# Prologue order, low-rank sum and the residual of a fused attention-and-FFN kernel

### Which function is being tuned?

```python
def nvfp4_qdq(x, select_num):        # 16-wide blocks; the last select_num columns are kept
    D = x.shape[-1]
    s = jnp.maximum(jnp.max(jnp.abs(x)) / (448.0 * 6.0), 1e-12)
    xb = (x / s).reshape(x.shape[:-1] + (D // BLOCK, BLOCK))
    sb = jnp.clip(jnp.max(jnp.abs(xb), axis=-1, keepdims=True) / 6.0, 1e-12, 448.0)
    a = xb / sb
    q = jnp.sign(a) * FP4_LEVELS[jnp.digitize(jnp.abs(a), FP4_BOUNDS)]
    dq = (q * sb).reshape(x.shape) * s
    return jnp.where(jnp.arange(D) >= D - select_num, x, dq)

xn = _layernorm(x)                                        # x: (2, 1024, 512) f32
attn = jnp.einsum('bsk,nk->bsn', xn, weight * elem_mask)  # 512x512, mask in 32x32 blocks
x2 = xn.reshape(2048, 512)
xq = nvfp4_qdq(x2[:, up_reorder_index], 128)
wg = nvfp4_qdq(w_gate[:, up_reorder_index], 128)          # w_gate, w_up: (1376, 512)
wu = nvfp4_qdq(w_up[:, up_reorder_index], 128)
h = jax.nn.silu(xq @ wg.T) * (xq @ wu.T)
hq = nvfp4_qdq(h[:, down_reorder_index], 128)
wd = nvfp4_qdq(w_down[:, down_reorder_index], 128)        # w_down: (512, 1376)
ffn = hq @ wd.T * mlp_output_scale + x2 @ lr_A @ lr_B     # rank 64
return x + attn + ffn
```

### Which lines change?

- The first turns of weights and x share a ring of four PSUM banks in an interleaved order (`FIRST`), with the first chunk's eight weight tiles among the first eight x tiles. The maxima of the weights are taken per group of 3 or 4 tiles instead of per tile. x is normalised in place, and its maximum is taken in two halves, `x_max`, after the attention weight.
- TensorE accumulates the low-rank product and the turned, masked weight in one PSUM bank per 128 rows (`w1p`, banks 1 to 4); before, both were copied or added by ScalarE and VectorE. The masking moves from VectorE to GpSimd.
- ScalarE scales the attention product out of PSUM and SyncE stores it without x. Four GpSimd DMAs of 1 MB add x to out later.
- The load of w_down is issued later; its row maxima move from the first-chunk loop to the first gate and up pairs.

```diff
+    FIRST = [("w", j) for j in range(4)] + [("x", t) for t in range(4)]
+    FIRST += [(n, 4 + i) for i in range(4) for n in ("w", "x")] + [("w", j) for j in range(8, 12)]
+    FIRST += [("x", t) for t in range(8, NT)] + [("w", j) for j in range(12, NW)]
+    RING = (0, 5, 6, 7)
...
+        def group_of(j):
+            return [g for g, (j0, n, _) in enumerate(WG) if j0 <= j < j0 + n][0]
+
+        def ring(n, i):
+            return ps[:, RING[FIRST.index((n, i)) % len(RING)], :]
...
-            sp.dma_start(wd_raw, w_down.rearrange("(c p) f -> p c f", p=P)).then_inc(s_wdl, 16)
...
+            store_w(0)
             store_x(0)
-            store_w(0)
+            store_w(1)
             store_x(1)
-            store_w(1)
             store_w(2)
-            sp.wait_ge(s_wTg[0], 16 * KT)
+            sp.dma_start(wd_raw, w_down.rearrange("(c p) f -> p c f", p=P)).then_inc(s_wdl, 16)
             store_x(2)
             store_x(3)
...
-            overall(0, ax, gx)
+            nm = msum.shape[2]
+            pool.wait_ge(s_up, 16)
+            pool.wait_ge(s_wTs[0], 16)
+            pool.wait_ge(s_wTs[1], 16)
+            pool.wait_ge(s_wmax, 2)
+            gather_w(0)
+            pool.wait_ge(s_mask, 2)
+            aw_b = aw.rearrange("p c (b j) -> p (c b) j", j=MASK_BLOCK)
+            g.tensor_tensor(aw_b, aw_b, msum[:, 1, :].unsqueeze(2).broadcast_to([P, nm, MASK_BLOCK]),
+                            ALU.mult).then_inc(s_wm, 1)
+            overall(3, awg, gwg)
+            overall(4, awu, gwu)
             overall(1, aw1, gw1)
             overall(2, aos, gos)
-            pool.wait_ge(s_up, 16)
-            pool.wait_ge(s_wTs[0], 48)
-            gather_w(0)
-            overall(3, awg, gwg)
-            overall(4, awu, gwu)
-            pool.wait_ge(s_w1f, KT)
+            overall(0, ax, gx)
+            pool.wait_ge(s_w1f, 1)
             gather_x(0)
-            pool.wait_ge(s_wTs[1], 32)
+            for n in (2, 3, 4):
+                pool.wait_ge(s_wTs[n], 16)
+            pool.wait_ge(s_wmax, 4)
             gather_w(1)
-            pool.wait_ge(s_wTs[2], 16)
-            pool.wait_ge(s_wmax, NW)
+            pool.wait_ge(s_wTs[5], 16)
+            pool.wait_ge(s_wmax, 6)
             gather_w(2)
-            overall(5, awd, gwd)
...
+            overall(5, awd, gwd)
             for p in range(4):
                 pool.wait_ge(s_wds[p], 16 * wd_stores[p])
+            pool.wait_ge(s_wdm, KT)
             for f in range(FT):
                 gather(RD[:, f * D:(f + 1) * D], wdt_dram, dix[:, f:f + 1], s_wdg)
+            pool.wait_ge(a_st, 16 * NT)
+            for q in range(4):
+                rows = slice(q * T // 4, (q + 1) * T // 4)
+                g.dma_start(out.rearrange("a s d -> (a s) d")[rows, :], x_rows[rows, :],
+                            accum_op=ALU.add, max_dma_last_dim=4 * D).then_inc(s_xadd, 16)
             overall(6, ah, gh)
...
             pe.wait_ge(s_atc, 1)
+
+            def ring_free(i):
+
+                if i >= len(RING):
+                    n, j = FIRST[i - len(RING)]
+                    if n == "w":
+                        pe.wait_ge(s_wTc, j + 1)
+                    else:
+                        pe.wait_ge(n_lo, j + 1)
+
+            def first_turn(i):
+                n, j = FIRST[i]
+                ring_free(i)
+                if n == "w":
+                    g0, count, _ = WG[group_of(j)]
+                    if j == g0:
+                        pe.wait_ge(s_wl[group_of(j)], 16 * count)
+                    turn4(ring(n, j), w_raw[:, j, :]).then_inc(s_wT, 1)
+                else:
+                    pe.wait_ge(n_xs, j + 1)
+                    turn4(ring(n, j), x_raw[:, j, :]).then_inc(n_xT, 1)
+
+            for i in range(len(FIRST)):
+                if FIRST[i] == ("x", 13):
+                    pe.wait_ge(s_mask, 1)
+                    nc.tensor.matmul(ps[:, 1, 0:msum.shape[2]], ones32, msum[:, 0, :], start=True,
+                                     stop=True).then_inc(s_mb, 1)
+                first_turn(i)
+
+
+            pe.wait_ge(s_wm, 1)
             for k in range(KT):
-                nc.tensor.matmul(ps[:, k, :], lrat[:, k * P:(k + 1) * P], lrb, start=True, stop=True).then_inc(s_ab, 1)
-
-
-            def norm_T(t, p):
-                pe.wait_ge(n_xs, t + 1)
-                if positive(t - 1):
-                    pe.wait_ge(n_lo, t - 1)
-                turn4(ps[:, 5 + p, :], xs[p]).then_inc(n_xT, 1)
-            norm_T(0, 0)
-            norm_T(1, 1)
-            with pe.Fori(0, NT // 2 - 1) as i:
-                norm_T(2 * i + 2, 0)
-                norm_T(2 * i + 3, 1)
-
-
-            pe.wait_ge(s_ms, 1)
-            nc.tensor.matmul(ps[:, 7, 0:msum.shape[2]], ones32, msum[:, 0, :], start=True, stop=True).then_inc(s_mb, 1)
-
-            def w_first(j):
-
-                turn4(ps[:, 5 + j % 2, :], w_raw[:, j, :]).then_inc(s_wT, 1)
-            pe.wait_ge(s_wl[0], 16 * CJ[1])
-            pe.wait_ge(n_lo, NT)
-            for j in range(8):
-                if j >= 2:
-                    pe.wait_ge(s_wTc, j - 1)
-                w_first(j)
-            pe.wait_ge(s_wm, 1)
-            pe.wait_ge(s_abc, KT)
-            for k in range(KT):
+                nc.tensor.matmul(ps[:, 1 + k, :], lrat[:, k * P:(k + 1) * P], lrb, start=True, stop=False)
                 for c in range(KT):
-                    m = turn(ps[:, k, c * P:(c + 1) * P], aw[:, c, k * P:(k + 1) * P])
-                m.then_inc(s_wmT, 1)
-            for j in range(8, NW):
-                pe.wait_ge(s_wTc, j - 1)
-                if j in CJ:
-                    c = CJ.index(j)
-                    pe.wait_ge(s_wl[c], 32 * CT[c])
-                w_first(j)
+                    m = nc.tensor.matmul(ps[:, 1 + k, c * P:(c + 1) * P], aw[:, c, k * P:(k + 1) * P], ident[:, :],
+                                         start=False, stop=(c == KT - 1))
+            m.then_inc(s_w1f, 1)
...
+            J0 = CJ[1]
+            pe.wait_ge(s_wTc, NW)
+            pe.wait_ge(n_lo, NT)
+            w_turn(0, 0, 0)
+            w_turn(1, 1, 7)
             pe.wait_ge(s_w1l, 1)
             attn(0, 0)
-            J0 = CJ[1]
-            w_turn(0, 0, 0)
-            w_turn(1, 1, 7)
             attn(1, 1)
...
-            def norm_max(t, p):
-                v.wait_ge(n_xs, t + 1)
-                V.tensor_reduce(amx[:, bass.ds(t, 1)], xs[p], AX.X, ALU.max, apply_absolute_value=True).then_inc(n_mx, 1)
-
-            def norm_low(t, p):
+            def norm_low(t):
                 v.wait_ge(n_hi, t + 1)
-                V.scalar_tensor_tensor(out=xhalf(t, 1), in0=four(ps[:, 5 + p, :]), scalar=XS, in1=xhalf(t, 0),
+                V.scalar_tensor_tensor(out=xhalf(t, 1), in0=four(ring("x", t)), scalar=XS, in1=xhalf(t, 0),
                                        op0=ALU.mult, op1=ALU.subtract).then_inc(n_lo, 1)
+
+            def w_max(g):
+                j0, n, _ = WG[g]
+                v.wait_ge(s_wl[g], 16 * n)
+                V.tensor_reduce(wmx[:, g:g + 1], w_raw[:, j0:j0 + n, :].rearrange("p j d -> p (j d)"), AX.X, ALU.max,
+                                apply_absolute_value=True).then_inc(s_wmax, 1)
 
             for t in range(HALF):
                 last = stats(t)
             variance(0, last)
             scale_and_shift(0)
-            norm_max(0, 0)
-            for i in range(HALF // 2 - 1):
-                norm_max(2 * i + 1, 1)
-                stats(HALF + 2 * i)
-                norm_low(2 * i, 0)
-                norm_max(2 * i + 2, 0)
-                stats(HALF + 2 * i + 1)
-                norm_low(2 * i + 1, 1)
-            norm_max(HALF - 1, 1)
-            stats(NT - 2)
-            variance(1, stats(NT - 1))
-            norm_low(HALF - 2, 0)
+            w_max(0)
+            for t in range(HALF):
+                last = stats(HALF + t)
+                if t < HALF - 1:
+                    norm_low(t)
+            variance(1, last)
+            norm_low(HALF - 1)
             scale_and_shift(1)
-            norm_max(HALF, 0)
-            norm_low(HALF - 1, 1)
-            with v.Fori(HALF // 2, NT // 2 - 1) as i:
-                norm_max(2 * i + 1, 1)
-                norm_low(2 * i, 0)
-                norm_max(2 * i + 2, 0)
-                norm_low(2 * i + 1, 1)
-            norm_max(NT - 1, 1)
-
+            w_max(1)
+            w_max(2)
+            norm_low(8)
+            w_max(3)
+            norm_low(9)
+            norm_low(10)
+            w_max(4)
+            norm_low(11)
             v.wait_ge(s_aw, 32)
-            nm = msum.shape[2]
             V.tensor_reduce(msum[:, 0, :], mk.bitcast(I32).rearrange("p (b j) -> p b j", j=MASK_BLOCK), AX.X,
-                            ALU.add).then_inc(s_ms, 1)
-            norm_low(NT - 2, 0)
-            norm_low(NT - 1, 1)
-            v.wait_ge(n_mx, NT)
-            V.tensor_reduce(ax, amx[:, :], AX.X, ALU.max).then_inc(s_amax[0], 1)
```

(223 more changed lines are left out.)

77 lines of the change are left out of this document (12 added, 65 removed).

### Where does the old version spend its time?

The page is one execution under the profiler, slowest core; times in us unless marked ns, Lnnn a source line. Parts: engine busy times, 40 slices in busy tenths (PEclk is TensorE's granted clock), DMA queues, the critical chain, the costliest instruction groups (busy, mean ns, idle before and its releaser), DMA issues.

```text
span 558.9 us, 7773 instructions
## 1 busy us (share of the span) xinstructions
PE 483.2 (86%) x2558; PEld 263.8 (47%) x2558; DVE 416.2 (74%) x727; ACT 204.0 (37%) x348; POOL 131.9 (24%) x133
## 2 busy tenths in 40 slices
PE   5557479998999999999999897999926599999993
PEld 2335455564555555544554445666612144444441
DVE  2889948888877788747567657878479999999710
ACT  2665443443444444422232212232222444444420
POOL 6720161431133211161000000000001344444430
PEclk9999878999999999999999999999976699999998
DMA  8994779975000000042000000000002588888872
GB/s 262 386 384 154 276 232 382 363 275 208 23 21 19 23 16 0 1 140 68 0 0 0 0 1 0 2 0 1 1 0 52 105 128 138 132 140 136 133 129 38
DMA packets 72136, 61.02 MB, mean 109 GB/s; under 512 B 51408, under 2 KB 56528, under 8 KB 72112
## 3 DMA queue, kind: packets, MB, share of 16 engines
q1 hardware_dynamic: 64416, 37.90, 24.3%
q0 software_dynamic: 7696, 22.81, 15.9%
HBM read 27.99 MB, written 21.17 MB: 88 GB/s over the span
## 4 chain that ended last, share of the span: by engine, by line
PE 68%; DVE 15%; DMA 5%; ACT 4%; issue 4%; POOL 2%; SPq 1%; DVEq 0%; POOLq 0%; ACTq 0%
PE ps L502 20%; PE ps L504 20%; PE ps L503 20%; PE ps L493 7%; DMA RH<-in_L_attn_data_dram 2%; DVE RX L878 1%; DVE amx L874 1%; DMA gate_up_turned_dram<-RH 1%; DVE RW L848 1%; DMA RH<-gate_up_turned_dram,uix 1%; PE ps L599 1%; DVE ps L1259 1%; POOL RH L401 1%; DVE RH L1055 1%; ACT RH L1479 1%
## 5 line engine op out<-in xcount | busy, mean ns | idle before, releaser
L502 PE MATMUL ps<-RW,RX 128*128 128x512 f16 (+1 forms) x448 | 162.1, 362 | 0.6 <-DVE RH L1055 0.6
L503 PE MATMUL ps<-RW,RX 128*128 128x512 f16 (+1 forms) x448 | 162.0, 362 | 0.0
L504 PE MATMUL ps<-RW,RX 128*128 128x512 f16 (+1 forms) x448 | 162.0, 362 | 0.0
L502 PE MATMUL ps<-RD,RX 128*128 128x512 f16 x176 | 68.8, 391 | 21.5 <-DMA RX<-RX 21.1
L1055 DVE SCALAR_TENSOR_TENSOR RH<-ps,sc,RH 128x512 f32 (+2 forms) x48 | 32.6, 680 | 51.3 <-ACT RH L1479 51.3
L503 PE MATMUL ps<-RD,RX 128*128 128x512 f16 x176 | 68.7, 391 | 0.0
L504 PE MATMUL ps<-RD,RX 128*128 128x512 f16 x176 | 68.6, 390 | 0.0
L1479 ACT ACTIVATE RH<-ps,sc 128x512 f32 (+2 forms) x48 | 30.7, 641 | 99.1 <-PE ps L504 99.0
L504 PEld LDWEIGHTS ps<-RW,RX 128*128 128x128 f16 (+1 forms) x448 | 44.0, 98 | 44.8 <-issue 0.8
L502 PEld LDWEIGHTS ps<-RW,RX 128*128 128x128 f16 (+1 forms) x448 | 44.1, 98 | 41.7 <-DVE RH L1055 1.2
L503 PEld LDWEIGHTS ps<-RW,RX 128*128 128x128 f16 (+1 forms) x448 | 44.1, 98 | 40.9 <-issue 0.8
(11 more groups left out here) (145 smaller groups left out, 724.0 us busy)
## 6 DMA issues: line engine op xcount, KB each, us to landing
RH<-in_L_attn_data_dram SPq DMA_DIRECT2D x8, 512.0 KB, 10.7
x_turned_dram<-RX SPq DMA_DIRECT2D x16, 256.0 KB, 4.5
gate_up_turned_dram<-RH SPq DMA_DIRECT2D x4, 1024.0 KB, 5.9
out_dram<-RH SPq DMA_DIRECT2D x16, 256.0 KB, 4.1
out_dram<-RX POOLq DMA_DIRECT2D x16, 256.0 KB, 4.0
RD<-in_L_ffn_w_down_dram SPq DMA_DIRECT2D x1, 2752.0 KB, 16.2
gate_up_turned_dram<-RH SPq DMA_DIRECT2D x2, 768.0 KB, 8.4
w_down_turned_dram<-RW SPq DMA_DIRECT2D x6, 256.0 KB, 7.0
```

The lines of the kernel that those rows point to most:

```text
L502: nc.tensor.matmul(dst, lh, rh, start=first, stop=False)
L503: nc.tensor.matmul(dst, lh, rl, start=False, stop=False)
L504: return nc.tensor.matmul(dst, ll, rh, start=False, stop=last)
```

### How long did it take before?

| | |
|---|---|
| median of 3 runs | 560.52 us (558.97 to 563.49) |
| the profiled execution | 560.83 us, span 558.9 us |
| PE busy | 483.2 us, 86% |
| DVE busy | 416.2 us, 74% |
| ACT busy | 204.0 us, 37% |
| POOL busy | 131.9 us, 24% |

### What was expected?

The prediction took a chain through four engines to bound the kernel up to 83.5 us, then TensorE. With the loop start unchanged and about 5 us gained later, 560.5 less about 5 gave 555.5 us, range 541 to 566.

### Did it help?

Change in run time: +2.3%.

| | before | after |
|---|---|---|
| median | 560.45 us (558.97 to 563.49) | 573.33 us (571.25 to 576.33) |
| ratio | | 1.0227, 95% interval 1.0157 to 1.0297 |
| profiled execution, and its span | 560.83 us, 558.9 us | 571.52 us, 569.7 us |
| first attention product starts | 75.20 us | 91.59 us |
| first 16 turns of the first-chunk loop | 90.59 us | 100.93 us |

The kernel is 2.3% slower. The loop over the first chunk begins 10.3 us later; of that 1.7 us is regained by the time the last addition to out is issued.

A forecast was written before the change was run, and what follows sets the result against it.

The forecast's parts named there:

- That the earlier weight store starts nothing by itself: Prologue: first weight store moves from 61 us to about 35, rows some 25 us earlier, but attention products wait for w1.
- Turns through the four-bank ring end near 61 us: Prologue: the 38 turns end near 61 us, their banks freed behind VectorE with most of 13.4 us of weight maxima between.
- Low-rank product and turns take 6 us: TensorE after the ring's turns: building w1 takes about 6 us, to 67 us.
- From w1 to the first product 14.6 us: VectorE, 67 to 82 us: w1 maximum 2.3, x halves 4.6 each, scales 0.8, low half of w1 2.3 us.
- The loop begins where it did: First-chunk loop: the chain sums to 82 us, so its start stays within a microsecond of before, 81.54 us.
- The rival that was named: Before the loop: TensorE idles, loop begins at 90 us, 567 us in all; chance of slower by over 1% 0.21.
- Passes of 6.93 us, bound by TensorE: First passes of the first-chunk loop: VectorE loses 13 sums and 4 maxima, but passes keep their 6.93 us.
- 4 to 6 us gained at the end of the loop and after it: Last loop passes and start of next stage, where VectorE stands in the chain: shorter by some 4 to 6 us.
- The DMAs that add x to out cost nothing: Later stages: the added DMAs fall where the DMA queues have room; no time counted for them.

### Why was the prediction wrong?

The main cause of the measured outcome: w1, the summed attention weight, is built last in the changed prologue, and the attention products with which TensorE fills the first-chunk loop wait for it. Before, both halves of w1 were there at 70.9 us and the loop waited for the gathered weight rows, whose first turns ran at 81.5 us. The first product starts at 91.6 us instead of 75.2 us and the loop 10.3 us later. Three edits to the path to w1 (both maxima of x reduced earlier, a buffer of its own for one group of turned weights, the cast of the identity at the start) brought the loop back to 90.8 us, from 90.6 us before the change, and the kernel to 560.5 us, a ratio of 1.0009 (0.998 to 1.0039).

- **That the earlier weight store starts nothing by itself: right.** The forecast said that the gathered rows come earlier but the loop waits for both halves of w1. Moving only the maxima of x brought the first product 5.35 us earlier and the loop 5.28 us.
- **Turns through the four-bank ring end near 61 us, since banks come free behind VectorE's maxima: wrong, this is the step that failed.** They ended at 68.9 us. The forecast counted VectorE's maxima and missed two waits. ScalarE may copy the ninth weight tile only after the first weight store has landed, since both use one buffer, and the store took 12.7 us in the chain, with the DMA engines moving 377 GB/s between 25 and 50 us; ScalarE stood for 6.45 us, and the second half of the normalisation stands behind that copy. With another buffer the first product came 5.5 us earlier. And the cast of the 128x128 identity took 1.98 us instead of 0.21 us. GpSimd's mask product ran beside it, as in every kernel where the cast took 1.98 us; at the start of the program, with no such product beside it, it took 0.23 us. Two low halves of x and a 2.8 us wait of TensorE stood behind it. With both waits removed (and the maxima of x moved) the turns ended at 59.7 us, so the two account for the whole miss. For the first product the cast counted little: the other two edits, run one at a time, gave 5.35 and 5.46 us of the 11.1 us of all three.
- **Low-rank product and turns take 6 us: too small.** They took 8.6 us, at full clock: four times 1.05 us and 1.09 us. The forecast counted 16 turns at 1.75 us, but the profile shows each turn of 128x128 as two instructions; the 16 blocks of w1 are 32 of them and took 4.4 us, and this is the 2.6 us that were missing.
- **From w1 to the first product 14.6 us: right in size,** 14.1 us measured (77.51 to 91.59 us). The forecast had both maxima of x in it, at 4.6 us each for 4.3 us.
- **The loop begins where it did: wrong by 10.3 us.** The two misses above, 7.9 us and 2.6 us, less the 0.5 us of the last step are 10.0 us, by which the first product came after the forecast 81.6 us. The other 0.3 us are that the forecast equated that moment with the start of the turns. Before, one attention product was done while the loop waited for its rows; now two stand between w1 and the first 16 turns, 9.3 us, so that w1 at 81.6 us would have given 90.9 us. The rival that was named, a low-rank sum and x maxima that end late and a loop that begins at 90 us, had the mechanism and too small a size. Its 567 us (560.5 plus the 6.5 us from 83.5 to 90) leaves out the 5 us of gain that the forecast subtracts, and it lies outside the stated range, which ends at 566 us.
- **Passes of 6.93 us, bound by TensorE: right.** VectorE's busy time in 20 us of the loop fell from 17.0 to 11.7 us and the passes stayed at 6.93 us.
- **4 to 6 us gained at the end of the loop and after it: mis-sized.** From the first passes to the first SILU it is 56.6 us instead of 59.5, a gain of 2.8 us; at the second SILU 1.4 us of it are left, and at the last of the first gate and up chunk 1.8 us (153.6 us instead of 155.4). Between 170 and 250 us TensorE is busy for 78.9 of 80 us, before as after, and VectorE, with the maxima of w_down, has more to do (66.6 us instead of 59.1) without holding anything up. What took back the 1 us by the second SILU was not tested.
- **The DMAs that add x to out cost nothing: right as far as it goes.** Without them the last addition to out was issued within 0.1 us of the same time and the kernel took 572.0 us; an effect of 1 to 2 us behind that point stays open.

The median missed the forecast of 555.5 us by 17.8 us. Of that, 10.3 us are the delay of the loop and 3.3 us the gain behind it that was counted too high (5 us against 1.7). In the profiled executions another 2.2 us stand between the last addition and the end (17.3 us against 15.1), and some 2 us are the spread of the runs: the medians are 12.9 us apart, the profiled executions 10.7 us. These last 4 us were not traced to a cause.

### What carries over to other kernels?

When a prologue is reordered to have one product ready sooner, list everything that the next stage waits for and follow the one that is now last; here the weights came early and the loop waited for w1. In an in-order program, work that the next stage does not yet wait for (a maximum of another tensor, a cast) belongs where its engine idles. Ahead of the wait is not enough: a maximum of x that VectorE took up 0.3 us before w1 was complete still held it for 4.2 us. A buffer that is shared with a store carries the store's latency, 12.7 us in a full DMA stretch, into the engine that refills it. And starting TensorE's work earlier gained nothing here: built 6.2 us earlier, behind a pause, w1 took 16.1 us at half the clock instead of 8.6 us.

### What did the runs show of the hardware?

- The build of w1 took 16.1 us at a granted clock of 0.50 and 8.6 us at 1.00, with the same instructions. At 0.50 TensorE was busy for 16.08 of 16.1 us and the clock did not rise within them; it had been busy for 3.16 of the 6.7 us before. The Trainium skill, "TensorE: Matmul & The Clock Gate", Part 1, names the same two levels and says that sustained activity releases the throttle. The levels agree; that the stretch stayed low from end to end doesn't fit, and the measurement decides.
- The cast of a 128x128 identity on VectorE took 0.21 us before the change, 0.23 us when moved to the start, and 1.98 us beside a GpSimd product of 128x2048 elements (59.16 to 62.80 us), with which it ended, at 62.88 us, to within the coarse times of GpSimd:

```profile
59.16 3.64 POOL L430 TENSOR_TENSOR RW<-RW 128x2048 f32<-128x2048 f32 x1 [7.75 <-DVE RW L928]
...
60.90 1.98 DVE L935 CAST ident<-ident 128x128 f16<-128x128 f32 x1
```

  A VectorE maximum of 1536 columns that started at 58.98 us and ran mostly beside the product took 1.75 us, as one at 51.44 us did before it. The Trainium skill, "SBUF — State Buffer", "Who interferes with whom", says that copy and cast can run in a mode that uses ports shared with GpSimd, and that the later of the two then blocks fully. The trace agrees with its 1.98 us.
- GpSimd's first all-reduce after the mask product began 5.7 us after that product had ended in the changed kernel (62.80 to 68.46 us), and 9.1 us after it with the three edits; nothing that the profile shows released it. In the changed kernel it held the weight scales, not w1; with the three edits it also made the second half of x and with it the maximum of w1 late. The Trainium skill, "GPSIMD Engine Reference", section 2.1, says that the first call of a freshly loaded kernel pays about 6 us with no instruction visible in the profile. The 5.7 us are near that, the 9.1 us are not, and no run here tells what the wait is.
